# Eight-core attention plus folded FFN: x and four weights through an f32 staging ring, cast by GpSimd

**Profile.** How to read it: one execution, slowest core, us unless ns; L and a number is a source line. 1 busy time by engine, 2 the same in 40 slices (tenths; PEclk the granted TensorE clock), 3 DMA queues, 4 the chain that set the end, 5 groups by cost and what they waited for, 6 DMA issues and landing times.

```text
span 936.2 us, 12385 instructions; the slowest of 8 cores (929.6 to 936.2 us)
## 1 busy us (share of the span) xinstructions
PE 890.8 (95%) x4212; PEld 403.9 (43%) x4297; DVE 409.5 (44%) x656; ACT 261.5 (28%) x389; POOL 230.6 (25%) x203
## 2 busy tenths in 40 slices
PE   2699998999999999999999999999999999999997
PEld 0244443444444344444444444444444444444443
DVE  1333322313322536726725653672672565353263
ACT  2567331331111531330412313133041231311200
POOL 1001000000000562425508225252540822520000
PEclk9799998999999999999999999999999999999999
DMA  9579999124624000130040022013004002001002
GB/s 171 87 127 138 168 212 170 23 46 78 103 60 165 1 1 0 46 135 1 1 180 1 1 90 90 1 46 135 1 1 181 1 1 91 1 1 55 36 1 90
DMA packets 10892, 64.08 MB, mean 68 GB/s; under 512 B 2512, under 2 KB 2896, under 8 KB 7248
## 3 DMA queue, kind: packets, MB, share of 16 engines
q0 software_dynamic: 3456, 27.99, 18.2%
q1 hardware_dynamic: 7376, 35.31, 10.1%
HBM read 74.50 MB, written 16.78 MB: 97 GB/s over the span
## 4 chain that ended last, share of the span: by engine, by line
PE 90%; DMA 5%; DVE 2%; ACT 1%; issue 1%; DVEq 0%; ACTq 0%; POOLq 0%
PE pb L426 23%; PE pb L460 23%; PE pb L340 17%; PE pb L474 12%; PE pb L294 4%; DMA WQb<-WQ 4%; PE pb L276 3%; DMA x<-xT 2%; PE pb L470 2%; PE pb L466 1%; PE pb L442 1%; PE pb L436 1%; ACT xsq L796 1%; PE pb L481 1%; DVE cumS L685 1%
## 5 line engine op out<-in xcount | busy, mean ns | idle before, releaser
L891 ACT ACTIVATE hsb<-pb,r1bS 128x512 bf16<-128x512 f32 x128 | 87.8, 687 | 228.5 <-PE pb L426 224.6
L460 PE MATMUL pb<-yn,R1Tb 128*128 128x512 bf16 x500 | 120.3, 379 | 2.4 <-DVE cumS L685 1.7
L426 PE MATMUL pb<-yn,AhF 128*128 128x512 bf16 x501 | 119.9, 379 | 2.0 <-DVE R1Tb L592 1.1
L474 PE MATMUL pb<-P,UO 128*128 128x512 bf16 x501 | 119.2, 379 | 0.4
L426 PE MATMUL pb<-yn,AhI 128*128 128x512 bf16 x502 | 114.0, 379 | 0.5
L1005 POOL TENSOR_TENSOR yn<-ybuf,accM 128x512 bf16<-128x512 f32 x56 | 69.0, 1270 | 156.3 <-ACT accM L911 156.3
L674 DVE TENSOR_TENSOR_SCAN cumS<-onesCol,carry,pb 128x512 f32<-128x512 f32 x56 | 71.6, 1279 | 79.6 <-PE pb L460 79.6
L460 PEld LDWEIGHTS pb<-yn,R1Tb 128*128 128x128 bf16 x512 | 49.8, 99 | 60.9 <-issue 3.1
L474 PEld LDWEIGHTS pb<-P,UO 128*128 128x128 bf16 x512 | 50.1, 98 | 60.2
L426 PEld LDWEIGHTS pb<-yn,AhF 128*128 128x128 bf16 x512 | 49.3, 98 | 61.3 <-issue 2.9
L426 PEld LDWEIGHTS pb<-yn,AhI 128*128 128x128 bf16 x512 | 49.4, 98 | 60.3 <-issue 2.0
(11 more groups left out here) (178 smaller groups left out, 943.5 us busy)
## 6 DMA issues: line engine op xcount, KB each, us to landing
ybuf<-xT SPq DMA_DIRECT2D x8, 2048.0 KB, 8.6
outT<-ybuf SPq DMA_DIRECT2D x32, 512.0 KB, 2.6
x<-xT POOLq DMA_DIRECT2D x8, 1024.0 KB, 12.2
Ub<-U POOLq DMA_DIRECT2D x1, 2048.0 KB, 22.4
WOTb<-WOT POOLq DMA_DIRECT2D x1, 2048.0 KB, 34.1
R1Tb<-R1T POOLq DMA_DIRECT2D x1, 2048.0 KB, 46.4
WQb<-WQ POOLq DMA_DIRECT2D x1, 2048.0 KB, 34.2
WINTb<-WINT POOLq DMA_DIRECT2D x1, 2048.0 KB, 21.9
```

The lines of the kernel that those rows point to most:

```text
L426: i = e.matmul(bank[n % 2], w[:, c * D + jc * 128:c * D + (jc + 1) * 128], rch(yn[s % 2], c), start=(c == 0), stop=(c == NCH - 1))
L460: i = e.matmul(bank[k], w[:, c * KR + (kc % 4) * 128:c * KR + (kc % 4 + 1) * 128], rch(yn[s % 2], c), start=(c == 0), stop=(c == NCH - 1))
L474: i = e.matmul(bank[k], UO[:, kc * D + dc * 128:kc * D + (dc + 1) * 128], rch(P2, kc), start=False, stop=(kc == NCH - 1))
L891: e.activation(hsb[n % 6], bank[n % 2], AF.Gelu, bias=r1bS[:, k % 8:k % 8 + 1]).then_inc(S["gelu"], 1)
```

**Old kernel.**

| what | value |
|---|---|
| median of 3 executions | 937.77 us (936.41 to 1083.41) |
| profiled execution, its own time | 937.98 us |
| span of its slowest core (core 6); other cores | 936.2 us; 929.6 to 934.1 us |
| TensorE busy | 890.8 us (95%) |
| VectorE, ScalarE, GpSimd busy | 409.5, 261.5, 230.6 us |
| TensorE busy in 0 to 20, 20 to 40 us | 3.23, 9.89 us |
| the same in 40 to 100, 100 to 120, 120 to 140, 140 to 160 us | 59.62, 18.83, 19.90, 16.80 us |
| granted clock (1.00 is full) in 20 to 40, 140 to 160 us | 0.74, 0.83; otherwise 1.00 from 40 to 300 us |
| GpSimd's queue of converting transfers | 27.99 MB, 18.2% of 16 engines' span |
| plain transfers of the other queue | 35.31 MB, 10.1% |

**Task.**

```python
# attention over channels: the softmax is 16x16 per head
xn  = layernorm(x); xn = xn * rsqrt(mean(xn*xn) + 1e-6) * norm_weight
q, k, v = split(xn @ w_qkv.T)                 # each 128 wide, 8 heads of 16
q, k = l2norm_over_tokens(q) * exp(temperature), l2norm_over_tokens(k)
attn = softmax(q @ k.T)                       # sum over all 4096 tokens
x = x + (attn @ v) @ w_out.T
# FFN
y = layernorm(x)
Q = y @ W_Q.T;  K = y @ W_K.T;  invQ = Q @ W_inv.T;  invK = K @ W_inv.T
def branch(q, k, V, W, U, b):                 # 8 experts of rank 64
    prod = (q @ V) * cumsum_over_tokens(k @ W)
    w = softmax(gelu(q @ router_w1.T + b1) @ router_w2.T + b2 + expert_bias)
    return ((prod * w) @ U + w @ b) / token_number
out = branch(Q, K, V_fwd, W_fwd, U_fwd, b_fwd) + alpha * branch(invQ, invK, W_inv_exp, V_inv, U_inv, b_inv)
x = x + out @ W_O.T
```

**Patch.** x and the weights U, WOT, R1T and WQ no longer come by converting transfers. They are cut into 32 pieces of 1 MB of f32 (128x2048; half an x tile or a quarter of a weight), which the sync queue brings in order into a ring of six slots. The slots lie in AvFI, AhF and AhI, which the folds fill later. GpSimd copies each piece from its slot into the bf16 tile (`stage_out`), and a slot is loaded again when its piece is copied. There are 3 x tiles in bf16 and not 4. wqf comes behind the first x tile and not ahead of everything; U's pieces come between x tiles 3 to 6. WQ no longer shares memory with q, k and their transposes. R1T and WOT are packed in two halves, so the UO, hF and hI folds take the first 512 columns of all eight row blocks before the second. In the attention pass ScalarE squares x in halves and takes the squared mean before the next tile's squares, and VectorE scales qkv of tile t before it works out the variance of tile t+1. R2 and Esel are loaded earlier.

```diff
+def _pack_halves(m):
+    p = _pack_cm(m).reshape(128, NCH, 2, 512)
+    return np.ascontiguousarray(p.transpose(0, 2, 1, 3).reshape(128, -1))
...
-    w["R1T"] = _pack_cm(np.ascontiguousarray(g["L0_ffn_router_w1"].T))
-    w["WOT"] = _pack_cm(np.ascontiguousarray(g["L0_ffn_W_O"].T))
+    w["R1T"] = _pack_halves(np.ascontiguousarray(g["L0_ffn_router_w1"].T))
+    w["WOT"] = _pack_halves(np.ascontiguousarray(g["L0_ffn_W_O"].T))
...
+def _pieces():
+    order = []
+    for t in range(NT):
+        order += [("x", t, 0), ("x", t, 1)]
+        if 3 <= t < 7:
+            order.append(("U", t - 3))
+    order += [("WOT", q) for q in range(4)]
+    order += [("R1T", q) for q in range(2)]
+    order += [("WQ", q) for q in range(4)]
+    order += [("R1T", q) for q in range(2, 4)]
+    return {p: i for i, p in enumerate(order)}
+PIECE = _pieces()
...
-    AvF = sb("AvF", [128, NCH * KR], BF16)
-    AvI = sb("AvI", [128, NCH * KR], BF16)
+    AvFI = sb("AvFI", [128, 2 * NCH * KR], BF16)
+    AvF, AvI = AvFI[:, 0:NCH * KR], AvFI[:, NCH * KR:2 * NCH * KR]
...
-    x16 = [at(f"x16_{i}", [128, NCH * TILE], BF16, (48 + 8 * i) * KB) for i in range(4)]
-    xsq = at("xsq", [128, NCH * TILE], BF16, 80 * KB)
-    wqc = at("wqc", [128, NCH * 384], BF16, 88 * KB)
-    wqf = at("wqf", [128, NCH * 384], F32, 36 * KB)
-    qk = [at(f"qk{i}", [128, 2 * TILE], BF16, (32 + 2 * i) * KB) for i in range(2)]
-    trs = [at(f"trs{i}", [128, 1024], BF16, (36 + 2 * i) * KB) for i in range(2)]
-    nsqj = at("nsqj", [128, TILE], BF16, 40 * KB)
-    ssb = [ssb0, at("ssb1", [128, TILE], F32, 42 * KB)]
+    stage = [ap_.bitcast(F32)[:, h * 2048:(h + 1) * 2048] for ap_ in (AvFI, AhF, AhI) for h in range(2)]
+    x16 = [at(f"x16_{i}", [128, NCH * TILE], BF16, (48 + 8 * i) * KB) for i in range(3)]
+    xsq = at("xsq", [128, NCH * TILE], BF16, 72 * KB)
+    wqf = at("wqf", [128, NCH * 384], F32, 32 * KB)
+    wqc = at("wqc", [128, NCH * 384], BF16, 80 * KB)
+    qk = [at(f"qk{i}", [128, 2 * TILE], BF16, (86 + 2 * i) * KB) for i in range(2)]
+    trs = [at(f"trs{i}", [128, 1024], BF16, (90 + 2 * i) * KB) for i in range(2)]
+    nsqj = at("nsqj", [128, TILE], BF16, 94 * KB)
+    ssb = [ssb0, at("ssb1", [128, TILE], F32, 95 * KB)]
...
+        def cast(*piece):
+            e.wait_ge(S["st_cast"], PIECE[piece] + 1)
         def a_stats(t):
             b0 = 2 * (t % 2)
-            e.wait_ge(S[f"x_in{t % 4}"], 16 * (t // 4 + 1))
             if t >= 2:
                 e.wait_ge(S["a_var"], t - 1)
-            column_sums(b0, negid, x16[t % 4], S["a_negm"])
-            e.wait_ge(S["a_sq"], t + 1)
-            column_sums(b0 + 1, invd, xsq, S["a_msq"])
+            for c in range(NCH):
+                if c % 4 == 0:
+                    cast("x", t, c // 4)
+                i = e.matmul(bank[b0], negid, rch(x16[t % 3], c), start=(c == 0), stop=(c == NCH - 1))
+            i.then_inc(S["a_negm"], 1)
+            for c in range(NCH):
+                if c % 4 == 0:
+                    e.wait_ge(S["a_sq"], 2 * t + c // 4 + 1)
+                i = e.matmul(bank[b0 + 1], invd, rch(xsq, c), start=(c == 0), stop=(c == NCH - 1))
+            i.then_inc(S["a_msq"], 1)
...
+                if name == "M":
+                    fold_group(FOLD[name] + k, lhs, (k % 8) * 128, rhs, D, (k // 8) * 512)
+                else:
+                    fold_group(FOLD[name] + k, lhs, (k % 8) * 128, rhs, 512, (k // 8) * 4096)
...
-        e.wait_ge(S["ld_U"], 16)
-        e.wait_ge(S["ld_WOT"], 16)
+        cast("U", 3)
+        cast("WOT", 1)
         fold_wide("UO", 0, 6, Ub, WOTb)
         e.wait_ge(S["n_rec"], 1)
         e.wait_ge(S["ld_identf"], 16)
         e.wait_ge(S["a_ev"], 3 * NT)
         e.transpose(bank[4][0:1, 0:128], rqk[:, 1:2], identf).then_inc(S["t_rk"], 1)
-        fold_wide("UO", 6, 10, Ub, WOTb)
+        fold_wide("UO", 6, 8, Ub, WOTb)
+        cast("WOT", 3)
+        fold_wide("UO", 8, 10, Ub, WOTb)
...
-        e.wait_ge(S["ld_WQ"], 16)
-        e.wait_ge(S["ld_R1T"], 16)
+        cast("WQ", 3)
...
+            if oc == 2:
+                cast("R1T", 3)
...
+            a_qkv(t)
             if t + 1 < NT:
                 a_var(t + 1)
-            a_qkv(t)
             a_trs(t)
...
+                k = g - FOLD[name]
+                return rch(dst, 2 * (k % 8) + k // 8 if wide else k)
...
         def a_sq(t):
-            e.wait_ge(S[f"x_in{t % 4}"], 16 * (t // 4 + 1))
-            if t >= 1:
-                e.wait_ge(S["a_msq"], t)
-            e.activation(xsq, x16[t % 4], AF.Square).then_inc(S["a_sq"], 1)
-
-        def a_scale(t):
+            for h in range(2):
+                e.wait_ge(S["st_cast"], PIECE[("x", t, h)] + 1)
+                if t >= 1 and h == 0:
+                    e.wait_ge(S["a_msq"], t)
+                part = slice(h * 2048, (h + 1) * 2048)
+                e.activation(xsq[:, part], x16[t % 3][:, part], AF.Square).then_inc(S["a_sq"], 1)
+        def a_mean_square(t):
             e.wait_ge(S["a_negm"], t + 1)
             if t >= 1:
                 e.wait_ge(S["a_s"], t)
             e.activation(m2b, bank[2 * (t % 2)], AF.Square).then_inc(S["a_m2"], 1)
+        def a_scale(t):
             e.wait_ge(S["a_var"], t + 1)
...
+        a_mean_square(0)
         a_scale(0)
         a_sq(1)
-        e.wait_ge(S["wq_c"], NCH)
         for t in range(NT):
             if t + 1 < NT:
-                a_scale(t + 1)
+                a_mean_square(t + 1)
             if t + 2 < NT:
                 a_sq(t + 2)
+            if t + 1 < NT:
+                a_scale(t + 1)
             a_norms(t)
...
-        for dst, name in ((wqf, "wqkvT"), (gammaS, "gamma"), (tempS, "temp"), (identf, "ident"),
-                          (alphaS, "alpha"), (alpha16, "alpha16"), (r1bS, "r1b"),
+        def stage_in(src, *piece):
+            n = PIECE[piece]
+            if n >= 6:
+                e.wait_ge(S["st_cast"], n - 5)
+            e.dma_start(out=stage[n % 6], in_=src).then_inc(S[f"st_in{n % 6}"], 16)
+        def x_load(t):
+            for h in range(2):
+                stage_in(dx[t * 128:(t + 1) * 128, h * 2048:(h + 1) * 2048], "x", t, h)
+        def weight_load(name, q):
+            stage_in(dw[name][:, q * 2048:(q + 1) * 2048], name, q)
+        e.dma_start(out=gammaS, in_=dw["gamma"]).then_inc(S["ld_gamma"], 16)
+        e.dma_start(out=tempS, in_=dw["temp"]).then_inc(S["ld_temp"], 16)
+        x_load(0)
+        e.dma_start(out=wqf, in_=dw["wqkvT"]).then_inc(S["ld_wqkv"], 16)
+        x_load(1)
+        x_load(2)
+        for dst, name in ((identf, "ident"), (alphaS, "alpha"), (alpha16, "alpha16"), (r1bS, "r1b"),
                           (r2bS, "r2b"), (ebS, "eb"), (nvinvS, "nvinv"), (selS, "sel")):
-            key = {"wqkvT": "ld_wqkv", "ident": "ld_identf"}.get(name, "ld_" + name)
+            key = {"ident": "ld_identf"}.get(name, "ld_" + name)
             e.dma_start(out=dst, in_=dw[name]).then_inc(S[key], 16)
+        for t in range(3, 7):
+            x_load(t)
+            weight_load("U", t - 3)
+        x_load(7)
+        for q in range(4):
+            weight_load("WOT", q)
+        for q in range(2):
+            weight_load("R1T", q)
+        for q in range(4):
+            weight_load("WQ", q)
+        for q in range(2, 4):
+            weight_load("R1T", q)
...
-        def x_load(t):
-            if t >= 4:
-                e.wait_ge(S["a_qkv"], 3 * (t - 3))
-                e.wait_ge(S["a_sq"], t - 3)
-            e.dma_start(out=x16[t % 4], in_=dx[t * 128:(t + 1) * 128, :]).then_inc(S[f"x_in{t % 4}"], 16)
-
-        for t in range(4):
-            x_load(t)
-            if t == 0:
-                load(identb, "ident", "ld_identb")
-        for t in range(4, NT):
-            x_load(t)
-        load(Ub, "U", "ld_U")
-        load(WOTb, "WOT", "ld_WOT")
+        def stage_out(dst, *piece):
+            n = PIECE[piece]
+            e.wait_ge(S[f"st_in{n % 6}"], 16 * (n // 6 + 1))
+            e.tensor_copy(dst, stage[n % 6]).then_inc(S["st_cast"], 1)
+        def x_cast(t):
+            if t >= 3:
+                e.wait_ge(S["a_qkv"], 3 * (t - 2))
+                e.wait_ge(S["a_sq"], 2 * (t - 2))
+            for h in range(2):
+                stage_out(x16[t % 3][:, h * 2048:(h + 1) * 2048], "x", t, h)
+        def weight_cast(dst, name, q):
+            stage_out(dst[:, q * 2048:(q + 1) * 2048], name, q)
+        load(identb, "ident", "ld_identb")
+        for t in range(3):
+            x_cast(t)
         load(bTb, "bT", "ld_bT")
-        load(R1Tb, "R1T", "ld_R1T")
-        e.wait_ge(S["a_qkv"], 3 * NT)
-        e.wait_ge(S["a_sq"], NT)
-        load(woutb, "woutT", "ld_wout")
-        e.wait_ge(S["a_gram"], NT)
-        e.wait_ge(S["a_nsq"], 2 * NT)
-        load(WQb, "WQ", "ld_WQ")
         load(R2b, "R2", "ld_R2")
         load(Eselb, "Esel", "ld_Esel")
+        for t in range(3, 7):
+            x_cast(t)
+            weight_cast(Ub, "U", t - 3)
+        x_cast(7)
+        for q in range(4):
```

(76 more changed lines are left out.)

**Predicted.** The prediction took TensorE to bound the kernel, so only its waits count. It summed 9.5 (start) - 2 (GpSimd) + 6.4 (junction) = 14 us gained, 937.8 to 924 us, range 917 to 936.

**Effect.** The kernel needs nearly the same time, 0.43% less.

The changed kernel takes 933.67 us (median of 12 executions) against 937.21 us for the kernel before (12 executions). The ratio is 0.9957, 95% interval 0.9943 to 0.9971. That is some 4 us faster, where 14 us were forecast. (A few executions, up to 1083 us before and 1028 us after, in which the cores of one die ran at a lower clock, are still in these two medians; the ratios and the times told with the experiments leave them out.)

A forecast was written before the change was run, and what follows sets the result against it.

The forecast's parts named there:

- The start: Kernel start up to the steady qkv matmuls: qkv begins near 29 us instead of 38.59, about 9.5 us gained.
- GpSimd's pace: Attention pass: a 128x2048 cast costs about 3.4 us, three some 10.3 against a 9.3 us tile period; 2 us charged.
- The junction: Start of the hF fold: TensorE's 3.3 us WQ wait and 3.1 us of slow first matmuls go, 6.4 us gained.
- The strongest way to the other side: x tiles: 4.5 us casts, or pieces no faster, make the period 13.5 us; four lose 17 us, ending near 943 us.

**Why the prediction was wrong.**

The direction was right and the size was not: 14 us forecast, about 4 measured.

**The main cause: a stall that the forecast had no term for.** The forecast charged GpSimd's casts only for what they would take of the attention pass (2 us) and put at nothing what they hold up on another engine. GpSimd's casts of the R1T and WQ pieces run back to back just when VectorE computes the norms of q and k. A `tensor_scalar_max` on 128x2 f32 numbers in SBUF then took 5.2 to 8.9 us, depending on the core, where it took 0.17 us before; VectorE's evictions of the UO fold (the copies of finished groups out of PSUM) queue behind it, and TensorE waited 0 to 4.38 us. On the slowest core the stretch from UO to hF took 38.1 us where 31.9 are needed: 4.4 us of waiting, and 1.8 us more, nearly all of it because the granted clock was 0.93 from 116 to 140 us (on the cores whose clock stayed at 1.00 a wait cost 0.2 us beyond itself). With one wait that holds the casts until VectorE is through, the kernel took 928.0 us in place of 933.7 (ratio to before 0.9899 in place of 0.9957). With casts and transfers left as they were and the max reading its input from PSUM, it took 927.7 us. With six such casts put into the kernel before, and nothing else of the change, the max took 11.0 us on every core and the time rose from 937.3 to 940.8 us. This cost 5 to 6 us of the 10 that were missing.

The Trainium skill, page "SBUF — State Buffer", section "Who interferes with whom", names the mechanism: VectorE's second pair of SBUF ports is GpSimd's only one and is held exclusively; copies, casts and tensor_scalar within SBUF can want it, and so does any operation with two inputs in SBUF, against a GpSimd operation that reads SBUF. The traces agree on who waits: the max within SBUF did (8.87 us) and the same max from PSUM did not (0.16), nor did a reduction (0.16); the product of two SBUF inputs took 1.84 us against 0.16. A reciprocal, which the section does not list, was not blocked either (0.17). The traces go beyond the page in how long: the page gives the pair to the one that starts first, for its whole instruction, and here one VectorE instruction waited through up to six GpSimd instructions that followed each other without a gap.

**The start: 9.5 us forecast, 3.7 to 4.9 measured.** qkv was to begin near 29 us; by the timelines it began at 34.7 on the slowest core (38.4 before), and on the mean of the cores at 33.9 (38.8 before). Two things in that step were off. The first landings came some 3 us late: the forecast had wqf at 15 us, and it was used from 18.4. The pieces then followed each other in about the 3.3 us forecast (the casts of tile 1 began at 21.1 and 24.4). And the forecast overlooked ScalarE's order. The squares of tile 1 stood behind the scale of tile 0, and that waits for a variance that VectorE works out only after the 4.3 us of wqc. With nothing changed but the order of these two on ScalarE (the squares of tile 1 ahead of the scale of tile 0), qkv began at 29.4 us on the mean of the cores, which is the forecast figure although the landings stayed as late. That run took about 924 us, since with the pass shifted the casts also had a gap sooner, the max took 1.5 to 5.2 us and TensorE nowhere waited for it; against the two runs that had only the stall removed (927.7 and 928.0 us) the earlier start is worth some 4 us. Stall and start together make up the 10 us that were missing. That the sum meets the forecast of 924 us so closely is in part luck: its landings were 3 us too early, its charge on GpSimd was not needed, and its gain at the junction was too high for seven of the eight cores.

**GpSimd's pace: 2 us charged, nothing lost.** The period of a tile stayed at 9.3 us. A piece was costed at 3.4 us, by scaling a 128x512 cast of 876 ns by four. It took 1.89 us. The two sizes give (1893 - 876) / 1536 = 0.66 ns per column and about 540 ns that don't scale. Three casts (5.7 us) fit in a tile's 9.3 us with room, and that room is the trap. GpSimd idles at the end of the pass (10.4 us on the slowest core), the ring's six slots fill up, and the casts that follow have no gap for VectorE.

**The junction: 6.4 us forecast, right for the core it was read from.** The wait for WQ (3.3 us) is gone, and hF's first 16 matmuls fell from 6.55 to 3.56 us. But these were rows of the slowest core of one execution; the other seven waited 0 to 1.8 us for WQ there, and their first 16 matmuls took 3.6 us already. Four of them, though, had a wait that the forecast did not see, 1.0 to 1.9 us for WOT ahead of the UO fold, and the change removed it too. Core 7 of the kernel before, by its timeline:

```profile
110.42 10.52 PE L340 MATMUL pb<-WOTb,Ub 128*128 128x512 bf16 x48 [1.93 <-DMA WOTb<-WOT]
...
144.22 3.61 PE L340 MATMUL pb<-R1Tb,WQb 128*128 128x512 bf16 x16 [1.83 <-DMA WQb<-WQ]
```

The UO stall took over the place of the WQ wait, so the hF fold of the slowest core began at 142.9 us, as before (143.2), and the 3.6 us that its span lost are the faster first matmuls and little else.

**The strongest way to the other side** (casts of 4.5 us, or pieces no faster than that) did not come about: 1.89 us and about 3.3 us.

**What to carry to other kernels.**

Before work goes to GpSimd, look through VectorE's queue for small operations that want the same ports: `tensor_scalar` within SBUF, or two SBUF inputs. Give such an operation a PSUM input, or let GpSimd start after it (0.16 and 0.17 us here in place of up to 8.87); its cost is not its size but the length of GpSimd's unbroken run. And where the time is that of the slowest of eight cores, a wait whose length depends on when pieces land is paid at its worst: here the max took 7.0 us on six cores and TensorE stood for 0.9 us on four of those, but 8.9 and 4.4 us on the slowest, which is the time.

**What the runs showed of the hardware that was not expected.**

- A VectorE instruction that is blocked by GpSimd does not get in between two GpSimd instructions that follow each other at once. It got in at a gap of 0.41 us, and on another core (core 1) at one of about 0.1 us, worked out from the starts of the casts. Six copies held it for 10.99 us.
- The block goes by form, and a small size does not spare an operation from it: 128x2 within SBUF 8.87 us, 128x2 from PSUM 0.16 us, in the same place amid the same casts.
- GpSimd's f32 to bf16 copy took 876 ns for 512 columns and 1893 ns for 2048, far from proportional.
- Plain f32 transfers and casts by GpSimd brought 1 MB each 3.3 us or so with all eight cores loading, where the converting transfer of an x tile (2 MB read) took 12.2 us from issue to landing (a median that holds the time behind other transfers, so not a rate).
- A pause of 4.38 us on TensorE was followed by matmuls at a lower granted clock (8 in 2.71 us and not 1.73; 0.93 on the mean of 116 to 140 us), while a pause of 2.60 us on core 0 cost 0.2 us beyond itself (34.66 us from UO to hF, less 31.9 and 2.60). The length of the pause alone does not decide: with the six copies added to the kernel before, a pause of 2.49 us was followed by 8 matmuls in 3.17 us, at a granted clock of 0.58 from 122.9 to 126.2 us, on a core that had also stood for 2.3 us shortly ahead of it.
